# A decoder block on eight cores: another order in the attention's tail, keys and queries split by other engines

### What is the reference?

```python
# x is (4, 512, 128); B, T, C = x.shape, 16 heads of 8
def proj(W):
    return jnp.einsum('btc,oc->bto', x, W).reshape(b, t, h, hd).transpose(0, 2, 1, 3) * inv_sqrt_c
k, q, v = proj(W_key), proj(W_query), proj(W_value)
scores = jnp.einsum('bhqd,bhkd->bhqk', q, k) * hd ** (-0.5)
scores = jnp.where(causal, scores, -jnp.inf)
weight = jax.nn.softmax(scores, axis=-1)
out = jnp.einsum('bhqk,bhkd->bhqd', weight, v)
out = out.transpose(0, 2, 1, 3).reshape(b, t, h * hd)
out = jnp.einsum('bto,po->btp', out, W_proj) * W_proj.shape[-1] ** (-0.5)
# then x = layernorm(x + out)
```

### Which lines change?

Keys are computed, copied and subtracted in two halves of 256 tokens; ScalarE makes part 1 of keys and queries instead of VectorE and GpSimd, and VectorE makes part 2 of both. The first stacking waits part by part. The copies of the values go from VectorE to ScalarE; VectorE copies the first pair of stacked queries. In the tail, turned scores of pair 3 come before the weighing of quad 0 and those of pair 7 behind the turning of the weighed values; VectorE masks pair 5 too; the fillers are placed anew.

```diff
--- before.py
+++ after.py
@@ -34,7 +34,7 @@
 QUADS = H // 4
 PARTS = 6
 LATER = 7 * OWN
-POOL_PAIRS = 6
+POOL_PAIRS = 5
 
 KEY_BANKS = (7, 4, 7, 4, 7, 4, 4, 7)
 SCORE_BANKS = (2, 3, 0)
@@ -426,13 +426,7 @@
             for half in range(2):
                 rstd_of(3, half, slice(2 * half, 2 * half + 2))
 
-            pool.wait_ge(q_sb, 1)
-            pool.tensor_tensor(rest[1][:], rest[1][:], part[1][0][:], ALU.subtract).then_inc(rest0[1], 1)
-            pool.wait_ge(rest0[1], 1)
-            pool.tensor_copy(part[1][1][:], rest[1][:]).then_inc(part1[1], 1)
-            pool.wait_ge(part1[1], 1)
-            pool.tensor_tensor(part[1][2][:], rest[1][:], part[1][1][:], ALU.subtract).then_inc(part2[1], 1)
-
+            pool.wait_ge(part2[1], 1)
             pool.wait_ge(vrow_ready, 1)
             pool.wait_ge(mq_sb, 2)
             for u in range(NU):
@@ -571,23 +565,30 @@
             act.wait_ge(mq_ps, 2)
             do(mq, bank[4][:], ACT.Copy).then_inc(mq_sb, 1)
             do(bias_scores[:], bank[5][:], ACT.Copy).then_inc(mq_sb, 1)
-            act.wait_ge(x3T_ps, 1)
-            do(x3T[:], bank[3][:], ACT.Copy).then_inc(x3T_sb, 1)
+            for half, b in enumerate((3, 1)):
+                act.wait_ge(x3T_ps, half + 1)
+                do(x3T[:, half * Q:(half + 1) * Q], bank[b][:, 0:Q], ACT.Copy).then_inc(x3T_sb, 1)
             act.wait_ge(own_ps, 1)
             do(x3ownT[:], bank[2][:, 0:Q], ACT.Copy).then_inc(own_sb, 1)
-            act.wait_ge(kq_ps, 1)
-            do(part[0][0][:], bank[5][:], ACT.Copy).then_inc(part0, 1)
-            act.wait_ge(kq_ps, 2)
-            do(part[1][0][:], bank[4][:, 0:Q], ACT.Copy)
-            do(rest[1][:], bank[4][:, 0:Q], ACT.Copy).then_inc(q_sb, 1)
+            for half, b in enumerate((5, 3)):
+                act.wait_ge(kq_ps, half + 1)
+                do(part[0][0][:, half * Q:(half + 1) * Q], bank[b][:, 0:Q], ACT.Copy).then_inc(part0, 1)
+            act.wait_ge(kq_ps, 3)
+            do(part[1][0][:], bank[4][:, 0:Q], ACT.Copy).then_inc(q_sb, 1)
+            for side, halves_of_rest in ((0, 2), (1, 1)):
+                act.wait_ge(rest0[side], halves_of_rest)
+                do(part[side][1][:], rest[side][:], ACT.Copy).then_inc(part1[side], 1)
 
             def stacked_k(p):
                 act.wait_ge(k_ps, p + 1)
                 do(stack_k[:, p], bank[KEY_BANKS[p]][:], ACT.Identity, bias=k_bias[:, 0:1]).then_inc(k_stacked, 1)
 
             def stacked_q(g):
-                act.wait_ge(q_ps, g + 1)
-                do(stack_q[:, 2 * g:2 * g + 2], tiles(bank[1], Q), ACT.Copy).then_inc(q_stacked, 1)
+                act.wait_ge(q_ps, g + 2)
+                if g == 0:
+                    do(stack_q[:, 1], bank[0][:, 0:Q], ACT.Copy).then_inc(q_stacked, 1)
+                else:
+                    do(stack_q[:, 2 * g:2 * g + 2], tiles(bank[1], Q), ACT.Copy).then_inc(q_stacked, 1)
 
             def maxima(g):
                 act.wait_ge(mT_ps, g + 1)
@@ -609,6 +610,13 @@
             stacked_q(1)
             stacked_k(3)
             stacked_k(4)
+            act.wait_ge(v_ps, 1)
+            for hg in range(2):
+                for s in range(2):
+                    h = 8 * hg + 4 * s
+                    last = do(vpad[:, :, h:h + 4, HD * s:HD * s + HD],
+                              tiles(bank[6])[:, :, h * HD:(h + 4) * HD].rearrange("p t (h d) -> p t h d", d=HD), ACT.Copy)
+            last.then_inc(v_sb, 1)
             stacked_k(5)
             maxima(0)
             stacked_q(2)
@@ -844,22 +852,18 @@
                 norm_apply(3, half, halves[half], lambda t: res3[:, t], x3)
 
 
-            dve.wait_ge(part0, 1)
-            V.tensor_tensor(rest[0][:], bank[5][:, 0:width[0]], part[0][0][:], ALU.subtract).then_inc(rest0[0], 1)
-            dve.wait_ge(rest0[0], 1)
-            V.tensor_copy(part[0][1][:], rest[0][:]).then_inc(part1[0], 1)
-            dve.wait_ge(part1[0], 1)
-            V.tensor_tensor(part[0][2][:], rest[0][:], part[0][1][:], ALU.subtract).then_inc(part2[0], 1)
-
-
-            dve.wait_ge(v_ps, 1)
-            dve.wait_ge(pool_set, 9)
-            for hg in range(2):
-                for s in range(2):
-                    h = 8 * hg + 4 * s
-                    last = V.tensor_copy(vpad[:, :, h:h + 4, HD * s:HD * s + HD],
-                                            tiles(bank[6])[:, :, h * HD:(h + 4) * HD].rearrange("p t (h d) -> p t h d", d=HD))
-            last.then_inc(v_sb, 1)
+            for half, b in enumerate((5, 3)):
+                dve.wait_ge(part0, half + 1)
+                V.tensor_tensor(rest[0][:, half * Q:(half + 1) * Q], bank[b][:, 0:Q],
+                                part[0][0][:, half * Q:(half + 1) * Q], ALU.subtract).then_inc(rest0[0], 1)
+            dve.wait_ge(q_sb, 1)
+            V.tensor_tensor(rest[1][:], bank[4][:, 0:Q], part[1][0][:], ALU.subtract).then_inc(rest0[1], 1)
+            for side in range(2):
+                dve.wait_ge(part1[side], 1)
+                V.tensor_tensor(part[side][2][:], rest[side][:], part[side][1][:], ALU.subtract).then_inc(part2[side], 1)
+
+            dve.wait_ge(q_ps, 1)
+            V.tensor_copy(stack_q[:, 0], bank[1][:, 0:Q]).then_inc(q_sb, 1)
 
             def row_maxima(g, first, end):
                 for k in range(first, end):
@@ -907,11 +911,11 @@
 
             dve.wait_ge(pv_done, 2)
             V.tensor_copy(pvs[:, 0], bank[7][:, 0:Q]).then_inc(pvs_ready, 1)
-            dve.wait_ge(pvT_ps, 1)
-            weighed(0, 0, NU * 4)
-
             live = live_as(live_k)
             for n in range(POOL_PAIRS, NPAIR):
+                if n == 6:
+                    dve.wait_ge(pvT_ps, 1)
+                    weighed(0, 0, NU * 4)
                 for i, diagonal in enumerate(diagonals(n)):
                     dve.wait_ge(exp_done, 2 * n + i + 1)
                     V.tensor_tensor(diagonal, diagonal, live[i], ALU.min).then_inc(live_dve, 1)
@@ -1205,16 +1209,29 @@
 
             arrived(pe, "pack_att")
             keep_warm(9, 7)
-            for t in range(NT):
-                pe.wait_ge(x_ready[2], t + 1)
-                last = turn(bank[3][:, t * P:(t + 1) * P], x3[:, t], ident[:])
-            last.then_inc(x3T_ps, 1)
-            for t in range(NT):
-                last = mmul(bank[2][:, t * OWN:(t + 1) * OWN], x3[:, t], own[:], start=True, stop=True)
-            last.then_inc(own_ps, 1)
+            def turn_x3(half):
+                for t in (2 * half, 2 * half + 1):
+                    pe.wait_ge(x_ready[2], t + 1)
+                    last = turn(bank[(3, 1)[half]][:, t % 2 * P:(t % 2 + 1) * P], x3[:, t], ident[:])
+                last.then_inc(x3T_ps, 1)
+
+            def own_tokens(half):
+                for t in (2 * half, 2 * half + 1):
+                    last = mmul(bank[2][:, t * OWN:(t + 1) * OWN], x3[:, t], own[:], start=True, stop=True)
+                return last
+
+            def keys(half):
+                pe.wait_ge(x3T_sb, half + 1)
+                mmul(bank[(5, 3)[half]][:, 0:Q], w_k[:], x3T[:, half * Q:(half + 1) * Q],
+                     start=True, stop=True).then_inc(kq_ps, 1)
+
+            turn_x3(0)
+            own_tokens(0)
+            turn_x3(1)
             pe.wait_ge(mq_sb, 2)
-            pe.wait_ge(x3T_sb, 1)
-            mmul(bank[5][:], w_k[:], x3T[:], start=True, stop=True).then_inc(kq_ps, 1)
+            keys(0)
+            keys(1)
+            own_tokens(1).then_inc(own_ps, 1)
             pe.wait_ge(own_sb, 1)
             mmul(bank[4][:, 0:Q], w_q[:], x3ownT[:], start=True, stop=True).then_inc(kq_ps, 1)
             for t in range(NT):
@@ -1227,6 +1244,8 @@
                 if KEY_BANKS[p] in KEY_BANKS[:p]:
                     pe.wait_ge(k_stacked, max(q for q in range(p) if KEY_BANKS[q] == KEY_BANKS[p]) + 1)
                 for i in range(3):
+                    if p == 0:
+                        pe.wait_ge((part0, part1[0], part2[0])[i], 2 if i == 0 else 1)
                     last = mmul(bank[KEY_BANKS[p]][:], sel_k[:, p, i], part[0][i][:], start=i == 0, stop=i == 2)
                 last.then_inc(k_ps, 1)
 
@@ -1234,16 +1253,23 @@
 
                 if g >= 1:
                     pe.wait_ge(q_stacked, g)
+                if g == 1:
+                    pe.wait_ge(q_sb, 2)
                 for pr in range(2):
+                    dst = bank[0][:, 0:Q] if (g, pr) == (0, 1) else bank[1][:, pr * Q:(pr + 1) * Q]
                     for i in range(3):
-                        last = mmul(bank[1][:, pr * Q:(pr + 1) * Q], sel_q[:, 2 * g + pr, i], part[1][i][:],
-                                    start=i == 0, stop=i == 2)
+                        last = mmul(dst, sel_q[:, 2 * g + pr, i], part[1][i][:], start=i == 0, stop=i == 2)
+                    if (g, pr) == (0, 0):
+                        last.then_inc(q_ps, 1)
                 last.then_inc(q_ps, 1)
 
             def scores(g, first, end):
 
-                pe.wait_ge(q_stacked, g + 1)
```

(19 more changed lines are left out.)

### What does the profiler show before the change?

How to read it: one execution, slowest core, us unless ns; L and a number is a source line. 1 busy time by engine, 2 the same in 40 slices (tenths; PEclk the granted TensorE clock), 3 DMA queues, 4 the chain that set the end, 5 groups by cost and what they waited for, 6 DMA issues and landing times.

```text
span 162.4 us, 2947 instructions; the slowest of 8 cores (158.2 to 162.4 us)
## 1 busy us (share of the span) xinstructions
PE 141.9 (87%) x1102; PEld 91.1 (56%) x1102; DVE 87.7 (54%) x297; ACT 76.4 (47%) x154; POOL 37.7 (23%) x57
## 2 busy tenths in 40 slices
PE   0499799999998899779899899998878999999980
PEld 0236345667663355444235355754454899999970
DVE  0064349946559997375996841445954413221133
ACT  3048775759502637227556548621361485324310
POOL 8100067034451001169103349011002000000002
PEclk9999999999999999999999959999999999999998
DMA  5289700049999400000000000000000000000001
GB/s 119 48 268 295 316 2 6 0 146 326 313 321 387 176 0 4 0 0 0 0 4 7 1 2 2 4 4 0 0 0 0 0 2 4 0 0 0 4 2 32
DMA packets 2873, 11.34 MB, mean 70 GB/s; under 512 B 473, under 2 KB 1321, under 8 KB 2346
## 3 DMA queue, kind: packets, MB, share of 16 engines
q1 hardware_dynamic: 2570, 10.88, 20.4%
q10 hardware_dynamic: 288, 0.26, 0.5%
HBM read 10.98 MB, written 0.13 MB: 68 GB/s over the span
## 4 chain that ended last, share of the span: by engine, by line
PE 63%; DVE 16%; DMA 9%; issue 4%; POOL 3%; ACT 2%; SPq 1%; POOLq 0%; DVEq 0%
PE bank L1492 10%; PE bank L1474 10%; DMA s_pack_ffn<-in_pack_ffn 6%; PE bank L1001 5%; PE bank L1318 4%; DMA xT<-in_xT 3%; PE bank L1230 3%; PE bank L1297 3%; PE bank L1257 3%; POOL rstd L401 2%; PE bank L1033 2%; DVE x L686 2%; DVE stats L675 2%; PE bank L1075 2%; PE bank L1239 2%
## 5 line engine op out<-in xcount | busy, mean ns | idle before, releaser
L401 POOL TENSOR_TENSOR rstd<-var,minus_half 128x2 f32<-128x2 f32 (+1 forms) x12 | 7.5, 624 | 74.8 <-DVE var L680 74.6
L1001 PE MATMUL bank<-warm 128*128 128x512 bf16 x91 | 24.2, 383 | 0.0
L458 ACT ACTIVATE level_mem<-bank 128x512 f32<-128x512 f32 (+2 forms) x30 | 12.6, 435 | 19.3 <-PE bank L1474 17.0
L1492 PEld LDWEIGHTS bank<-experts,level_mem 128*128 128x128 f32 x144 | 18.6, 191 | 1.0 <-ACT level_mem L458 0.2
L1492 PE MATMUL bank<-experts,level_mem 128*128 128x128 f32 x144 | 18.9, 276 | 0.0
L1474 PE MATMUL bank<-x5T,experts 128*128 128x256 f32 x72 | 18.5, 382 | 0.0
L874 DVE CUSTOM_DVE_ANT_0 level_mem<-bank,s_pack_sel 128x512 bf16<-128x512 f32 (+1 forms) x32 | 16.4, 553 | 3.8 <-PE bank L1257 3.7
L984 DVE SCALAR_TENSOR_TENSOR hq_mem<-bank,gates,hq_mem 128x128 f32<-128x128 f32 x16 | 5.6, 350 | 18.3 <-PE bank L1492 18.3
L1001 PEld LDWEIGHTS bank<-warm 128*128 128x128 bf16 x91 | 8.5, 99 | 8.6 <-issue 0.9
L1474 PEld LDWEIGHTS bank<-x5T,experts 128*128 128x128 f32 x72 | 12.4, 191 | 1.5 <-ACT x5T L458 0.5
L458 ACT ACTIVATE decay_mem<-bank 128x896 f32<-128x896 f32 (+1 forms) x12 | 9.7, 823 | 4.7 <-PE bank L1297 3.5
(11 more groups left out here) (253 smaller groups left out, 269.9 us busy)
## 6 DMA issues: line engine op xcount, KB each, us to landing
experts<-in_w SPq DMA_DIRECT2D x3, 1536.0 KB, 18.0
s_pack_sel<-in_pack_sel SPq DMA_DIRECT2D x1, 1712.0 KB, 10.1
s_pack_ffn<-in_pack_ffn SPq DMA_DIRECT2D x1, 768.0 KB, 9.4
s_pack_cross<-in_pack_cross SPq DMA_DIRECT2D x1, 748.0 KB, 11.2
s_pack_lev<-in_pack_lev SPq DMA_DIRECT2D x1, 576.0 KB, 5.5
s_pack_mem<-in_pack_mem SPq DMA_DIRECT2D x1, 576.0 KB, 11.7
s_pack_out<-in_pack_out SPq DMA_DIRECT2D x1, 384.0 KB, 9.9
s_pack_bc<-in_pack_bc SPq DMA_DIRECT2D x1, 320.0 KB, 4.7
```

The costliest lines, as they stand in the source:

```text
L401: pool.tensor_tensor(rstd[:, k - 1, tt], var[:, k - 1, tt], minus_half[:, tt], ALU.pow).then_inc(rstd_ready[k - 1], 1)
L458: return nc.scalar.activation(out_, in_, func, **kw)
L1001: mmul(bank[free][:], warm[:, 0:P], warm[:], start=True, stop=True)
L1492: last = mmul(bank[2 + 2 * (e % 2) + u][:, 0:P], act_h[:, e % 2, c, u * P:(u + 1) * P], experts[:, e, FF + c * P:FF + (c + 1) * P], start= ...
```

### How fast was the old version?

| | us |
|---|---|
| median of 3 runs | 164.52 (163.49 to 165.65) |
| the profiled execution, its own time | 164.25 |
| its span, the slowest of 8 cores (158.2 to 162.4) | 162.4 |
| TensorE busy in the span | 141.9 |
| VectorE busy | 87.7 |
| ScalarE busy | 76.4 |
| GpSimd busy | 37.7 |

### What did the forecast say?

One chain from transposed tokens to stacking was to bound the front, ScalarE's exponents the tail. Gains of 0.65 + 1.6 = 2.25 us, about 1 without the clock, were taken as 2.0: 162.5 us, 160.8 to 164.4 (8 in 10).

### Did it help?

New time over old: 0.9924, so faster.

The changed kernel took 162.64 us (median of 20 runs, 161.8 to 165.3) against 164.44 us for the kernel before (20 runs, 162.68 to 168.75). The two medians differ by 1.80 us. The ratio is 0.9924, with a 95% interval of 0.9899 to 0.9950: faster by 1.25 us, which is within 2%. The ratio compares fast runs alone: any such program has a second, slower state in which the cores of a die show a lower clock, and runs in it are left out. The profiled execution has a span of 161.1 us on its slowest core, core 0; the others lie between 158.1 and 160.3 us.

A forecast was written before the change was run, and what follows sets the result against it.

The forecast's parts named there:

- The front was to gain 0.65 us: From transposed tokens to stacking: first stacking done at about 72.35 instead of 73.11, less a little for VectorE's query work.
- Two of the three stacking matmuls: At the first stacking: two of three matmuls run before the last part, instead of all three starting (0.81 us) after it.
- The halves were to gain nothing: At the keys: ScalarE copies own tokens before the keys' first half, so the subtraction still ends near 70.4.
- ScalarE's cast of 0.60 us: At the keys: ScalarE casts in 0.60 us instead of VectorE's 0.83, with a hand-over each way.
- A clock that stays up: At weighing quad 0 and the turned scores behind it: two fillers before the maxima return 0.99 + 0.3 us.
- ScalarE's exponents were to bound the tail: Late tail: the last exponents end at 103.65, their mask starts at 103.68, and weighing follows at 104.17.
- turning pair 3 before weighing quad 0: In the tail: brings ScalarE's exponents forward by what the clock gives and about 0.3 us more.
- Masking pair 5 on VectorE: In the tail: gains nothing, as weighing did not wait for GpSimd there.
- The sum: Whole kernel: 0.65 + 1.6 = 2.25 us if the clock holds on the slowest core, about 1 if not; 2.0 taken.

The follow-up runs named there:

- The front alone: The changed kernel with the tail of the kernel before, so only halves, ScalarE casts and part-by-part stacking are new; ratio 1.0032 (0.9956 to 1.0108).
- the tail alone: The kernel before with the changed tail (order, fillers, pair 5 masked on VectorE) and its own front; ratio 0.9919 (0.9855 to 0.9983).

### Why the prediction held, and which of its steps did not

The prediction was 162.5 us, from a gain of 2.0 us on 164.52; the kernel took 162.64, and the ratio of 0.9924 (0.9899 to 0.9950) is a gain of 1.25 us. The main cause has two parts. First, every core whose clock holds starts the first scores 0.82 us sooner, 7.88 instead of 8.70 us after the first transposition of x3 (the attention's input tokens), and still has this gain at the end of attention (40.67 instead of 41.49 us): part 2 of the keys is made 0.46 us sooner (5.95 instead of 6.41 us after that transposition, on core 7), and stacking starts without waiting for it. Second, two filler matmuls ahead of the maxima of quad 2 keep TensorE's clock up in the weighing behind them. It had fallen to half there (1.2 of 2.4 GHz; 0.54 of full as the mean of 93 to 96 us on the slowest core) on six of eight cores and had cost each of them 1.33 to 1.41 us. Put alone into the kernel before, these fillers kept the clock up at the weighing on all eight cores, though the time of the slowest core moved by no more than its noise (ratio 0.9985, 0.9940 to 1.0031); taken out of the changed kernel, they left four of eight with the low clock. Over all kernels it was 0 of 40 cores with them and 13 of 24 without.

That the forecast time came within 0.14 us is in part luck: three of its steps failed, two of its terms were too small, a third far too large, and the losses outside the front and the weighing were not in it.

Point by point:

- **The front was to gain 0.65 us, with VectorE's query copy taken off.** Right in kind, 0.82 in size at the first scores; the first stacking itself starts 0.71 us sooner (5.84 instead of 6.55 us after the first transposition of x3).
- **Two of the three stacking matmuls were to run before the last part of the keys.** Right. Before, stacking started 0.14 us after part 2 was made; changed, it starts 0.11 us ahead of that. This was not run alone.
- **The halves were to gain nothing, as ScalarE copies the own tokens first.** This step failed. With the keys whole and the own tokens ahead of them the scores started 0.24 us later (8.12 us), since the third stacking matmul waited 0.31 us for part 2. The subtraction ended 4.56 us after the first transposition with halves, 4.74 before the change, and 4.92 with whole keys in the changed kernel. The wait for the own tokens is real, but the second key matmul and the first half's copy and subtraction overlap.
- **ScalarE's cast of 0.60 us was to replace VectorE's 0.83.** This step failed too: not ScalarE's speed carries the gain. With the cast left on VectorE in the changed kernel, the scores started just as early, because the cast then took 0.43 us. In the kernel before it took 0.82 on the seven cores where GpSimd, at work on the queries, had started its own subtraction 0.13 us ahead; on the eighth, where the cast started first, it took 0.43 and GpSimd's subtraction 0.91 instead of 0.67. What helps is that GpSimd no longer works at its side. The Trainium skill, page "SBUF — State Buffer", section "Who interferes with whom", says that only the port pair of VectorE and GpSimd contends, and by an exclusive lock. These durations agree, though no run here shows the port itself. Once the parts are early enough, TensorE's own order is the bound: own queries, values and four fillers, with stacking right behind them.
- **A clock that stays up was to give 0.99 + 0.3 us.** Right in kind, 1.33 to 1.41 us where it had fallen. It is a gain only on those cores.
- **ScalarE's exponents were to bound the tail, and turning pair 3 before weighing quad 0 to give 0.3 us more.** This failed. The whole new tail with the old front ended attention at 41.42 instead of 41.49 us on full-clock cores, 0.07 us. In the kernel before, TensorE already had work without a break up to the last weighing: on core 7 it weighed, then summed own tokens (from 103.15) and turned weighed values (from 103.64), and the last weighing followed at 104.17, when exponents (103.65) and mask (103.97) were done. In the changed kernel the exponents come forward 0.1 us beyond the front's gain (those of pair 7 start 34.23 us after the first transposition, 35.15 before, 0.92 less where the front gave 0.82), and TensorE still has the same work ahead of the last weighing.
- **Masking pair 5 on VectorE was to gain nothing.** Nothing contradicts it: with the order it is within the 0.07 us. It was not run by itself.
- **The sum assumed that nothing else changes on the slowest core.** This is where the rest went. The time is that of the slowest of eight cores, and they lost time elsewhere. In the profiled execution core 0 ran at 0.50 from 66 to 72 us and reached the scores at 10.91 instead of 7.88 us, a loss of 3.02 us. The four cores of die 1 had a mean clock of 0.84 to 0.88 among the experts (134 to 138 us) and took 54.96 to 55.20 us from attention to the end, against 54.12 to 54.15 on die 0. And even die 0 took 0.33 us longer there than the 53.8 us of the kernel before. The front alone saved 0.67 us in the mean over all cores, and the tail alone 0.78, each good to about 0.2. The slowest core shows less of it: the front's ratio by itself was not to be told from 1 (0.9956 to 1.0108).

The 0.33 us lie at the very end and belong to the changed program. From VectorE's last instruction to the end of the span it is 2.31 to 2.36 us on all 32 cores of the four kernels that have both a new front and the new order of the tail, and 1.96 to 2.02 on all 32 of the other four, the front alone and the tail alone among them. On a core of each kind with a full clock, TensorE, VectorE and ScalarE run alike from attention up to there; the difference is a wait of 0.40 instead of 0.06 us between two of GpSimd's closing semaphore instructions. Why it is there stays open. It takes 0.33 of the 0.82 us that the front and the new order give each core.

The Trainium skill, page "TensorE: Matmul & The Clock Gate", Part 1, describes a peak-current limit at 13/16 of the clock once three cores of a die run dense matmuls. The 0.81 of core 7 from 132 to 136 us is that share, and all four cores of one die show it while the other die is at 1.00. By that page it would hold while the load lasts; here the clock was back at 1.00 from 140 to 144 us with TensorE busy for all 4.00, so the measurement decides. The front and the tail do not touch that stretch, and the runs do not lay it to the change: in another set of runs (165.86 us for the kernel before) the kernel before with only the two fillers had it too, with 56.4 us from attention to the end on die 0, and in a third set the changed kernel with whole keys and the one with VectorE's cast of the keys had 1.00 on all eight cores. Whether the new timing makes it more frequent stays open.

The same page says of the gate that its check runs freely and does not start with the kernel, so that where it strikes varies. This agrees with cores of the same program that had the low clock or not (6 and 2 in the kernel before).

Open as well: whether the halves make the low clock at the keys rarer. It came on 1 of 32 cores with halves and on 9 of 32 with whole keys; the one cost 3.02 us and the nine 1.0 to 1.5 each. Putting whole keys back into the changed kernel gave 4 of 8 against 1 of 8, which points to the halves, but each is a single execution.

### What carries over to other kernels?

Look at the granted clock of every core, not of the slowest alone: a fall that strikes some cores by chance sets the time of a kernel that is as slow as its slowest core, and here two fillers in an idle gap ahead of it cost nothing (attention ended at 41.49 us on full-clock cores with and without them). Before work is moved from VectorE to a faster engine, ask what slows it where it is; here the neighbour had to go, not the cast. A gain of 0.8 us that each core shows was lost in the slowest of eight, so cut each core's time at fixed instructions and compare the pieces.

### What was not expected of the hardware?

- Behind an idle gap of 0.67 us, with TensorE busy for 2.33 of the 3 us ahead on the slowest core, the clock fell to half on 13 of 24 cores; with two fillers in that gap, 0.60 us together, it did so on 0 of 40.
- A float32 to bfloat16 cast of 128x512 in SBUF took VectorE 0.43 us alone and 0.82 us where a subtraction of GpSimd had started 0.13 us ahead. Where the cast started 0.04 us ahead it took 0.43, and GpSimd's subtraction of 128x256 took 0.91 instead of 0.67. VectorE's following subtraction took 0.77 beside GpSimd and 0.69 alone (its 128x512 part).
- TensorE was granted 0.81 on all four cores of one die from 132 to 136 us, among the experts, which cost 0.8 to 1.1 us; in another set of runs a die of the kernel before with two fillers took 56.4 us from attention to the end, against the 53.8 of the kernel before, with 0.81 there too.
- The end of the program cost 0.33 us more on every core, between two closing semaphore instructions of GpSimd, though no instruction of the change lies near it.
